# A vision tower on eight cores: transposed soft attention, 256-row units for router and experts, and a new plan

## The chip, the cores and the metric

One Trainium2 chip, all 8 NeuronCores, one program. Each core takes 8 of the 64 images; weights are repeated on every core and the cores don't talk to one another. The metric is the device time of the slowest core in microseconds.

## The reference, cut to what matters

```python
# tokens of an image: 196 patches of 768 numbers -> 192 channels; 1 class token; positions
tokens = concat([class_token, patches @ W_map.T + b_map]) + positions          # 197 x 192
x = (tokens - mean(tokens)) / sqrt(var(tokens) + eps) * ln_w + ln_b            # over the image
q, k, v = per_head(x, Wq, Wk, Wv) + biases                                     # 12 heads of 16
h = tokens + softmax(q @ k.T / 4) @ v
h = concat([cls_tok, h])                                                       # 198 x 192
# fixed-point attention: every product rounded to a grid of 2**-8 in 16 bits, no softmax
x = qfix(layernorm(h), 32, 16)
q, k, v = [qfix(x @ qfix(w).T + qfix(b), 16, 8) for w, b in qkv]
h = h + qfix(concat_heads(qfix(qfix(q @ k.T, 16, 8) @ v, 16, 8)) @ qfix(wp).T + qfix(bp), 32, 8)
# two of eight experts for each row
x = layernorm(h)
probs = softmax(x @ router_w.T + router_b)
top, ids = top_k(probs, 2)
h = h + sum((top / (sum(top) + 1e-9)) * (x @ expert_w[ids].T + expert_b[ids]))
```

## The kernel before

An image is 198 rows (one spare row, the class token's place and 196 patches) in two tiles of 99 rows (T), rows on the partitions. For each image `step_table` lists some 150 small steps in the stages load, embed, soft, qkv, fixed, route and experts, each with the engines that can do it, a cost in ns, the steps that it waits for and, for a TensorE step that fills PSUM, the step that empties it. The class `Plan` runs this list once in Python, when the kernel is built: it places each step on an engine and a PSUM tile by cost, latency and a rank (image number times STAGGER, the rest of the chain, a constant BACK of the stage), and its order is then written out for each engine. So up to three images are under way at once, and each engine's queue is in strict order. PSUM is split by kind: two G tiles (one bank), two S tiles (two banks, the scores), two T tiles (bf16 flips).

- load, embed: the patches (XT) and W_map are split in fp32r parts, high and low (`patches_high`, `patches_low`, L543 and L546), multiplied in three passes (L806 to L808), and tokens are taken up by VectorE with their row sums (`tokens_kept`, L1239). After the norm the rows are turned (`rows_turned`), and q, k (L865) and v (L874) are float32 products.
- soft: q and k are split in three bf16 parts and laid in stacks of 96 numbers a head (stackA; `float_high_part` L1044, `float_residue` L1262, L1267, `float_low_part` L546). For each of 6 pairs of heads the stack is turned by 8 flips (L794), copied to stA (L543), and multiplied for the maxima (L923). VectorE takes the negated row maxima (L1273), splits them in three bf16 parts in four small steps (`maxima_split`, L1286 to L1292); these are turned and copied to rows 96 to 98 of stA, and a second score product (L940) gives scores less maxima for the exponentials (L1113). Two pairs' results go through the product with v (L961), a flip back and the division.
- qkv, fixed: the same in fixed point, through int16 copies. Its scores (L951) are products of 64 rows, of two heads in the two halves of stB.
- route, experts: per image, H2 is normed (bnC, x3), turned and split (xTC). A float32 router product (L1005, L1006) and 23 small VectorE steps make the gates (`gates`, L1415 to L1472); 8 groups of five products (`five_products`, L844 to L848), one for a tile and a pair of experts, are added with their gates by VectorE (L1491).
- setup: one load of W_map, then the patches, addends, and the rest; VectorE quantises three weights in twelve passes (`quantised`, L1213 to L1216), and W_b and W_e are split in high and low parts by whoever the plan names.

Of the kernel before, what the change touches and what calls it, by code (L numbers as in the profile page):

```python
# [7 lines left out]
F32 = mybir.dt.float32  # L28
# [9 lines left out]
W = 192  # L38
# [12 lines left out]
SLOTS_A, SLOTS_B = 6, 4  # L51
SKA, SKB = SLOTS_A * DH, SLOTS_B * DH
# [7 lines left out]
GATE_STEPS = 20  # L60


D_XT, D_TOK, D_STACK, D_V, D_H, D_H2, D_XTC, D_ACC, D_HM, D_PARTS = 2, 3, 2, 2, 3, 3, 3, 2, 2, 4

def step_table(images):
# [13 lines left out]
    add("load.x", "SP", 2500, f"load.high0-{D_XT} load.low0-{D_XT} load.high1-{D_XT} load.low1-{D_XT}")  # L81
    for k in (0, 1):
        either(f"load.high{k}", {"ACT": 590, "DVE": 370}, "load.x embed.ptok-1")
        either(f"load.low{k}", {"POOL": 1400, "DVE": 690}, f"load.high{k}")

    add("embed.ptok", "PE", 3760, "load.low0 load.low1 setup.low_map", "G", "embed.tok")
    add("embed.tok", "DVE", 470, f"embed.ptok setup.addend soft.H-{D_TOK}")
    add("embed.psum", "PE", 10, "embed.tok", "G", "embed.negmean")
    add("embed.negmean", "DVE", 70, "embed.psum")
    add("embed.sq", "ACT", 880, "embed.negmean")  # L90
    add("embed.psq", "PE", 10, "embed.sq", "G", "embed.var")
    add("embed.var", "DVE", 70, "embed.psq")
# [12 lines left out]
    add("embed.mid", "DVE", 470, "embed.resid")
    either("embed.mid2", {"DVE": 290, "ACT": 740}, "embed.mid")
    either("embed.low", {"POOL": 1600, "DVE": 870}, "embed.mid")
    add("embed.pv", "PE", 700, "embed.xT", "G", "embed.v")
    add("embed.v", "ACT", 520, f"embed.pv soft.pz2-{D_V}")

    for p in range(PAIRS):
        add(f"soft.pst{p}", "PE", 350, f"soft.pst{p - 1}" if p else "embed.mid2 embed.low setup.identb", "T", f"soft.st{p}")
        either(f"soft.st{p}", {"ACT": 720, "DVE": 480},
            f"soft.pst{p} " + (f"soft.psc{p - 3}" if p >= 3 else f"soft.psc{p + 3}-1"))
        add(f"soft.pmx{p}", "PE", 340, f"soft.st{p}" + (f" soft.pmx{p - 1}" if p else ""), "S", f"soft.mx{p}")
        add(f"soft.mx{p}", "DVE", 890, f"soft.pmx{p} " + (f"soft.n4_{p - 1}" if p else "soft.n4_5-1"))
        for n in range(1, 5):
            more = "" if n > 1 else (f" soft.pnm{p - 2}" if p >= 2 else f" soft.pnm{p + 4}-1")
            add(f"soft.n{n}_{p}", "DVE", 75, (f"soft.n{n - 1}_{p}" if n > 1 else f"soft.mx{p}") + more)
        add(f"soft.pnm{p}", "PE", 80, f"soft.n4_{p}", "T", f"soft.nm{p}")  # L120
        either(f"soft.nm{p}", {"DVE": 384, "ACT": 480}, f"soft.pnm{p}")
        add(f"soft.psc{p}", "PE", 340, f"soft.nm{p}" + (f" soft.psc{p - 1}" if p else ""), "S", f"soft.p{p}")
        zed = f"soft.pz{(p - 4) // 2}" if p >= 4 else f"soft.pz{(p + 2) // 2}-1"
        add(f"soft.p{p}", "ACT", 720, f"soft.psc{p} {zed} setup.low_map setup.bias1_b")
    for g in range(GROUPS):
        add(f"soft.pz{g}", "PE", 830, f"soft.p{2 * g} soft.p{2 * g + 1} embed.v" + (f" soft.pz{g - 1}" if g else ""), "G", f"soft.z{g}")
        either(f"soft.z{g}", {"ACT": 220, "DVE": 330}, f"soft.pz{g} " + (f"soft.pzt{g - 2}" if g >= 2 else f"soft.pzt{g + 1}-1"))
        add(f"soft.pzt{g}", "PE", 220, f"soft.z{g}", "G", f"soft.hm{g}")
# [12 lines left out]
    add("qkv.pxT", "PE", 340, "qkv.x2", "G", "qkv.xT")
    either("qkv.xT", {"ACT": 400, "DVE": 530}, "qkv.pxT qkv.low-1 qkv.high-1")
    either("qkv.high", {"DVE": 280, "ACT": 420}, "qkv.xT qkv.pv-1")
    either("qkv.low", {"POOL": 980, "DVE": 540}, "qkv.high")
    for t in (0, 1):
        add(f"qkv.pqk{t}", "PE", 820, "qkv.low setup.bias1_b" + (" qkv.pqk0" if t else ""), "G", f"qkv.qk{t}")
        add(f"qkv.qk{t}", "ACT", 370, f"qkv.pqk{t} qkv.mid-1")
    add("qkv.pv", "PE", 830, "qkv.pqk1", "G", "qkv.v")
    add("qkv.v", "ACT", 370, "qkv.pv qkv.vB-1")
    add("qkv.hq", "ACT", 730, f"qkv.qk0 qkv.qk1 fixed.pst5-{D_STACK}")  # L150
    add("qkv.hk", "ACT", 730, "qkv.hq")
    add("qkv.mid", "DVE", 470, "qkv.hk")
    either("qkv.mid2", {"DVE": 300, "ACT": 900}, "qkv.mid")
    add("qkv.vB", "ACT", 410, f"qkv.v fixed.pz2-{D_V}")

    for p in range(PAIRS):
        add(f"fixed.pst{p}", "PE", 175, f"fixed.pst{p - 1}" if p else "qkv.mid2 setup.identb", "T", f"fixed.st{p}")
        either(f"fixed.st{p}", {"ACT": 480, "DVE": 270}, f"fixed.pst{p} " + (f"fixed.psc{p - 2}" if p >= 2 else f"fixed.psc{p + 4}-1"))
        add(f"fixed.psc{p}", "PE", 340, f"fixed.st{p}" + (f" fixed.psc{p - 1}" if p else ""), "S", f"fixed.s{p}")
        add(f"fixed.s{p}", "ACT", 720, f"fixed.psc{p} " + (f"fixed.f{p - 2}" if p >= 2 else f"fixed.f{p + 4}-1"))  # L160
        zed = f"fixed.pz{(p - 4) // 2}" if p >= 4 else f"fixed.pz{(p + 2) // 2}-1"
# [1498 lines left out]
```

## Time and profile before

| | |
|---|---|
| median of 2 runs | 410.75 us (410.64 to 410.87) |
| the profiled execution's own time | 408.19 us |
| its span, slowest core | 406.4 us |
| spans of the 8 cores | 390.2 to 406.4 us |
| mean granted TensorE clock, slowest core | 0.886 |

The page and the views are of that one execution, on core 0. PE is TensorE's matmuls, PEld its weight loads, DVE VectorE, ACT ScalarE, POOL GpSimd, SP the engine that issues the DMAs. A row of a group names line, engine, operation, output and inputs, shape and count, then busy time and the mean of one. Matmuls overlap, so the busy time of a group over its count says more than the mean of one. PEclk is the granted share of full clock.

### The profile page before, as it was taken

How to read it: one execution, taken by the hardware profiler on the slowest of the kernel's cores; microseconds unless marked ns; L12 is line 12 of the kernel's file. 1: busy time of each engine (PE TensorE's matmuls, PEld its weight loads, DVE VectorE, ACT ScalarE, POOL GpSimd, SP SyncE). 2: the span in 40 equal slices, each digit the busy share in tenths (PEclk: the TensorE clock that was granted, in tenths of full speed). 3: DMA queues.
4: the chain of work that ended last, by engine and by line, in shares of the span. 5: the costliest groups of instructions: out<-in, count | busy, mean ns of one | idle time of the engine just before them, and what ended most of it. 6: DMA issues, size and time to landing. Idle time of an engine off the chain costs nothing.

```text
span 406.4 us, 9716 instructions; the slowest of 8 cores (390.2 to 406.4 us)
## 1 busy us (share of the span) xinstructions
PE 350.4 (86%) x3360; PEld 282.4 (69%) x3360; DVE 329.0 (81%) x1081; ACT 238.7 (59%) x423; POOL 79.3 (20%) x113
## 2 busy tenths in 40 slices
PE   0506669989899999999999999999999999998896
PEld 0406567769678777868878867787776787776664
DVE  7329986486847989999799795998977978888885
ACT  1104837533756897887987895897667866411100
POOL 7303340010301405403311402111101110001100
PEclk9955955566857999999999995999999999999999
DMA  7762220000100200000000000000000000000000
GB/s 185 206 206 65 62 52 9 0 2 2 33 30 2 62 2 2 2 2 2 2 2 2 2 2 2 2 1 2 2 17 2 2 15 2 17 17 0 17 16 29
DMA packets 10142, 10.95 MB, mean 27 GB/s; under 512 B 640, under 2 KB 9421, under 8 KB 9968
## 3 DMA queue, kind: packets, MB, share of 16 engines
q1 hardware_dynamic: 10096, 10.35, 9.2%
q8 instruction: 28, 0.46, 0.5%
q14 instruction: 18, 0.15, 0.1%
HBM read 9.13 MB, written 1.22 MB: 25 GB/s over the span
## 4 chain that ended last, share of the span: by engine, by line
PE 66%; DVE 18%; issue 6%; DMA 3%; SPq 3%; POOL 2%; ACT 2%; DVEq 0%; ACTq 0%; POOLq 0%
PE T L794 9%; PE G L961 9%; PE G L844 6%; PE S L923 5%; PE S L940 4%; PE G L990 4%; PE G L794 4%; PE G L865 3%; PE G L848 3%; PE G L847 3%; PE G L846 3%; PE G L845 3%; DVE acc L1491 3%; DMA clsrow<-cls_dram 3%; SPq L769 3%
## 5 line engine op out<-in xcount | busy, mean ns | idle before, releaser
L1273 DVE TENSOR_REDUCE nm<-S 99x4 f32<-99x792 f32 x48 | 46.9, 977 | 16.1 <-PE S L923 15.3
L1491 DVE SCALAR_TENSOR_TENSOR acc<-G,gate,acc 99x192 f32<-99x192 f32 x112 | 46.5, 417 | 7.4 <-PE G L848 4.5
L1113 ACT ACTIVATE PA<-S 99x800 f32<-99x800 f32 x48 | 39.9, 836 | 7.9 <-PE S L940 7.5
L543 ACT ACTIVATE stA<-T 3x400 bf16<-3x400 bf16 (+1 forms) x51 | 30.6, 602 | 23.1 <-PE T L794 22.6
L1044 ACT ACTIVATE S<-S 99x800 int16<-99x800 f32 x48 | 39.7, 835 | 6.8 <-PE S L951 6.6
L806 PE MATMUL G<-W_map_high,XT_high 128*99 128x192 f32 x96 | 27.3, 285 | 13.3 <-POOL xTC_low L1561 13.2
L794 PE MATMUL T<-identb,stackA 100*96 100x100 bf16 x384 | 30.3, 232 | 3.0 <-DVE stackA L546 1.4
L794 PEld LDWEIGHTS T<-identb,stackA 100*96 100x96 bf16 x384 | 27.8, 145 | 6.5 <-issue 5.0
L543 DVE COPY stA<-T 96x800 bf16<-96x800 bf16 (+1 forms) x45 | 23.0, 511 | 10.7 <-PE T L794 9.7
L940 PE MATMUL S<-stA 99*99 99x200 bf16 x192 | 29.1, 281 | 2.2 <-ACT stA L543 1.8
L923 PE MATMUL S<-stA 96*99 96x198 bf16 x192 | 29.6, 285 | 0.0
L844 PE MATMUL G<-We_high,xTC_high 128*99 128x384 f32 x64 | 25.1, 392 | 4.4 <-DVE acc L1491 3.7
L806 PEld LDWEIGHTS G<-W_map_high,XT_high 128*99 128x99 f32 x96 | 18.7, 195 | 13.4 <-issue 13.2
L961 PE MATMUL G<-PA,vA 99*32 99x200 f32 x384 | 26.6, 388 | 1.4 <-DVE acc L1491 0.6
L807 PE MATMUL G<-W_map_low,XT_high 128*99 128x192 f32 x96 | 26.7, 279 | 0.0
L808 PE MATMUL G<-W_map_high,XT_low 128*99 128x192 f32 x96 | 26.7, 278 | 0.0
L940 PEld LDWEIGHTS S<-stA 99*99 99x99 bf16 x192 | 20.4, 142 | 8.2 <-ACT stA L543 3.5
L923 PEld LDWEIGHTS S<-stA 96*99 96x99 bf16 x192 | 21.6, 147 | 4.9 <-issue 2.5
L961 PE MATMUL G<-SB,vB 99*32 99x200 f32 x384 | 23.0, 349 | 0.0
L848 PE MATMUL G<-We_low,xTC_low 97*99 97x384 f32 x64 | 21.7, 339 | 0.0
L546 POOL TENSOR_TENSOR xTC_low<-xTR,xTC_high 128x198 fp32r<-128x198 f32 (+1 forms) x14 | 8.7, 642 | 66.4 <-ACT xTC_high L543 45.7
L847 PE MATMUL G<-We_high,xTC_high 128*99 128x384 f32 x64 | 21.6, 337 | 0.0
(197 smaller groups left out, 959.5 us busy)
## 6 DMA issues: line engine op xcount, KB each, us to landing
XT<-x_dram SPq DMA_DIRECT2D x8, 588.0 KB, 5.6
SB<-w_e_dram SPq DMA_DIRECT2D x1, 1536.0 KB
out_dram<-acc SPq DMA_DIRECT2D x8, 148.5 KB
PA<-wmap_dram SPq DMA_DIRECT2D x1, 576.0 KB, 4.4
PA<-w_b_dram SPq DMA_DIRECT2D x1, 576.0 KB
Wp<-w_p_dram SPq DMA_DIRECT2D x1, 288.0 KB
Wa<-w_a_dram SPq DMA_DIRECT2D x1, 218.2 KB
addend<-pos_dram SPq DMA_DIRECT2D x1, 148.5 KB
```

Of the source, the lines that this page charges most:

```text
L543: return nc.scalar.activation(dst, src, ACT.Copy) if self.key == "ACT" else nc.vector.tensor_copy(dst, src)
L794: return nc.tensor.matmul(dst, src, eye_, start=True, stop=True, is_transpose=True)
L806: mm(dst, x_high[:, c, rows], w_high[:, c, columns], start=(c == 0), stop=False)
L844: mm(dst, x_high[:, 0, rows], w_high[:, 0, columns], start=True, stop=False)
L848: return mm(dst, x_low[0:B_LOW + 1, 1, rows], w_low[0:B_LOW + 1, 1, columns], start=False, stop=True)
L923: last = mm(s[0:T, h, t * ROWS:(t + 1) * ROWS], stA[0:SKA, p % 3, 0, h, t * TP:t * TP + T], keys, start=True, stop=True)
L940: last = mm(s[0:T, h, t * 2 * TP:(t + 1) * 2 * TP], st[:, 1, h, t * TP:t * TP + T], st[:, 0, h, :], start=True, stop=True)
L961: last = mm(b[32 * j:32 * j + 32, 0:2 * TP], v[:, t, 4 * g + j, :], weights[0:T, pair, j % 2, t, :], start=(t == 0), stop=(t == 1))
L1044: return nc.scalar.activation(dst, src, ACT.Copy, scale=scale)
L1113: nc.scalar.activation(PA[0:T, (PAIRS * i + p) % D_PARTS].rearrange("p h c r -> p h (c r)"), bank(f"soft.psc{p}", i)[0:T, :, 0:4 * TP], AC ...
L1273: v.tensor_reduce(nm[:, p % 2, :].rearrange("p (h t) -> p h t", h=2), bank(f"soft.pmx{p}", i)[0:T, :, 0:2 * ROWS].rearrange("p h (t r) -> ...
L1491: v.scalar_tensor_tensor(acc[:, d, t, :], bank(f"experts.pe{u}", i)[0:T, e * W:(e + 1) * W], gate[:, i % D_XTC, t, 2 * q + e:2 * q + e + 1 ...
```

## The change

1. Soft attention without stacks. The normed tokens are written with 32 columns a head (`xp`) and turned as 128-row groups of four heads. A product with placed weights (Wqk, 64 rows and 128 columns for two heads) gives q and k already transposed, in slots. ScalarE copies the high part (fp32r, `soft.hi`), VectorE makes high and low parts in place (`soft.q`, `soft.k`: high times -1 or 0 plus the product). The scores are fp32r products of 64 rows, heads in the two halves of the array. The maxima go in two parts (one copy, one subtraction for a group of 4 heads), three flips of maxima for an image in float32 (four instructions each) and two copies each.
2. Weights: wmap, patches and their parts in two halves, each with its own semaphore; W_b, w_p, b_p, b_b quantised by ScalarE through int16; the soft weights placed by 12 small products; W_e, w_r, b_e loaded after the patches of image 3.
3. PSUM: one pool of four G and two S tiles, no T.
4. Router and experts on units of 2 x 128 rows: the H2 rows of all images, one after the other, are moved by DMA to rows2 (`move.rows`); 1584 rows make seven units, the last of 48 rows. The router's 8 columns stand in We ahead of the first two experts.
5. Gates by comparing all pairs of logits (8 x 8 in bf16): 13 steps and copies of the logits, for a unit.
6. Plan: new costs, an overlap of engines, a price for a change of tiling (SWITCH, STAY), a constant for every step (EXTRA); where a TensorE step that fills PSUM has spare time ahead of it in the plan, products of `ones` are issued into its tile first, and 40 at the start.

```diff
-D_XT, D_TOK, D_STACK, D_V, D_H, D_H2, D_XTC, D_ACC, D_HM, D_PARTS = 2, 3, 2, 2, 3, 3, 3, 2, 2, 4
+D_XT, D_TOK, D_STACK, D_V, D_H, D_H2, D_ROWS, D_XTC, D_ACC, D_HM, D_PARTS, D_HIGH = 2, 3, 2, 2, 3, 2, 3, 2, 2, 2, 4, 2
...
+            def qk_float(i, g):
+                pe.wait_ge(*done("embed.xT1" if g == 2 else "embed.xT0", i))
+                b = vacant(f"soft.pqk{g}", i)
+                for s in (0, 1):
+                    for pair in (0, 1):
+                        rows = slice(pair * PART, (pair + 1) * PART)
+                        last = mm(b[:, pair, s * ROWS:(s + 1) * ROWS], Wqk[rows, g, s, :], xTA[rows, g, :],
+                                  start=True, stop=True)
+                last.then_inc(pe_done["soft"], 1)
...
+                columns = slice(s * ROWS, (s + 1) * ROWS)
+                v.scalar_tensor_tensor(stA[:, g, s], hiA[:, (GROUPS * i + g) % D_HIGH, :, columns], low_rows[:, s:s + 1],
+                                       bank(f"soft.pqk{g}", i)[:, :, columns], ALU.mult, ALU.add)\
+                    .then_inc(dve_done["soft"], 1)
...
+                for t in (0, 1):
+                    for h in (0, 1):
+                        rows = slice(h * PART, (h + 1) * PART)
+                        last = mm(s[0:T, h, t * ROWS:(t + 1) * ROWS], stA[rows, g, 0, pair, tile_rows(t)],
+                                  stA[rows, g, 1, pair, :], start=True, stop=True)
...
+            def rows_to_units(i):
+                sp.wait_ge(*done("fixed.H2", i))
+                for t, p, n, u, tile, q in runs_of(i):
...
+                    sp.dma_start(rows2[q:q + n, u % D_ROWS, tile, :], H2[p:p + n, i % D_H2, t, :])\
+                        .then_inc(rows_moved[i % D_H2], 16)
...
+                first, n = (NE + 2 * q * W, 2 * W) if q else (0, NE + 2 * W)
+                five_products(vacant(f"experts.pe{u}", i)[:, 0:n], xTC_high[:, d], xTC_low[:, d], We_high, We_low,
+                              unit_rows(t), slice(first, first + n)).then_inc(pe_done["experts"], 1)
...
+            def kept_streaming(step, i, fillers):
+                if fillers and step in kind:
+                    b = vacant(step, i)
+                    spare = b[0:T, 0, 0:T] if kind[step] == "S" else b[0:T, 0:T]
+                    for _ in range(fillers):
+                        mm(spare, ones[:], ones[:], start=True, stop=True)
...
+                here, other = (logits[:, 0:n].unsqueeze(axis).to_broadcast([RT, n, NE, NE]) for axis in (3, 2))
+                v.tensor_tensor(dst[:, 0:n], other, here, op).then_inc(dve_done["experts"], 1)
...
+                v.scalar_tensor_tensor(kept[:, 0:n], ahead[:, 0:n], 1.5, exps[:, 0:n], ALU.is_lt, ALU.mult)\
+                    .then_inc(dve_done["experts"], 1)
...
+    FILLER, KEPT_FREE, FILLED = 170.0, 100.0, 1.0
+    SWITCH, STAY, LEAN = 95.0, 8423.76, {"DVE": 266.82}
+    STAGGER, WINDOW = 32768.95, 100.0
...
+        return max(0, int((self.spare[step, image] - self.KEPT_FREE) * self.FILLED / self.FILLER))
```

## Rows read from the trace of the kernel before

**Rows 1.** Page, part 1: busy time, share of the span, instructions of each engine

```profile
PE 350.4 (86%) x3360; PEld 282.4 (69%) x3360; DVE 329.0 (81%) x1081; ACT 238.7 (59%) x423; POOL 79.3 (20%) x113
```

**Rows 2.** Stretches: length, busy time (instructions) of PE, PEld, DVE, ACT, POOL, clock, DMA

```profile
0.00:60.00 60.00, 24.54 (x177) 23.59 (x178) 41.61 (x58) 18.84 (x36) 23.82 (x47) 0.75 0.47 127
140.00:240.00 100.00, 95.75 (x1182) 78.11 (x1181) 90.35 (x306) 85.15 (x152) 24.24 (x25) 1.00 0.01 4
60.00:406.40 346.40, 325.88 (x3184) 258.83 (x3182) 287.39 (x1025) 219.90 (x387) 55.47 (x66) 0.91 0.03 10
```

**Rows 3.** The five stretches at the lower clock, same columns: the second, the sum

```profile
51.00:85.10 34.10, 30.72 (x213) 25.99 (x214) 22.87 (x57) 18.86 (x34) 4.65 (x5) 0.50 0.07 19
sum 92.20, PE 74.94 PEld 61.88 DVE 58.07 ACT 43.33 POOL 12.01; mean PE 14.99 PEld 12.38 DVE 11.61 ACT 8.67 POOL 2.40
```

**Rows 4.** The start, timeline and (xn) chain: start, length, instruction, idle before

```profile
18.08 0.25 PE L808 MATMUL G<-W_map_high,XT_low 128*99 128x192 f32 x1
...
27.94 0.76 DVE L1213 TENSOR_SCALAR PA<-PA 128x1152 f32<-128x1152 f32 x1 [14.31 <-DMA clsrow<-cls_dram]
...
31.66 0.56 DVE L1239 SCALAR_TENSOR_TENSOR tok<-G,addend 99x384 f32<-99x384 f32 x1
...
37.27 0.62 DVE xn L1256
...
65.93 0.84 ACT L1113 ACTIVATE PA<-S 99x800 f32<-99x800 f32 x1 [1.31 <-PE S L940]
```

**Rows 5.** TensorE's groups, 140 to 240 us: count, busy us, mean ns, idle before

```profile
L940 PE MATMUL S<-stA 99*99 99x200 bf16 x80 | 10.5, 253 | 1.0 <-ACT stA L543 0.6 <-DVE nm L1273 0.2
L794 PE MATMUL T<-identb,stackA 100*96 100x100 bf16 x152 | 10.1, 209 | 0.8 <-DVE stackA L543 0.6 <-DVE nms L1292 0.2
L951 PE MATMUL S<-stB 64*99 64x200 bf16 x80 | 7.3, 265 | 0.2 <-ACT PA L1113 0.2
L794 PE MATMUL T<-identb,nms 100*3 100x100 bf16 x80 | 6.8, 207 | 0.0
L865 PE MATMUL G<-Wa,xTA 97*99 97x192 f32 x24 | 4.7, 331 | 0.1
L794 PE MATMUL G<-ident,x 99*128 99x99 f32 x20 | 2.7, 259 | 0.6 <-DVE x L1353 0.6
L874 PE MATMUL G<-Wa,xTA 97*99 97x96 f32 x16 | 1.8, 254 | 0.0
```

**Rows 6.** TensorE by PSUM tile over the span, stretches view: G, S, T

```profile
0.00:406.40 406.40, 256.56 (x2016) 0.89 0.10 27
0.00:406.40 406.40, 75.33 (x576) 0.89 0.10 27
0.00:406.40 406.40, 63.70 (x768) 0.89 0.10 27
```

**Rows 7.** Stretches view: last 20 us with all engines; xTR on TensorE alone

```profile
380.00:400.00 20.00, 19.71 (x95) 13.88 (x94) 17.31 (x64) 0.22 (x1) 0.05 (x1) 1.00 0.08 23
0.00:406.40 406.40, 8.77 (x64) 0.89 0.10 27
```

**Rows 8.** VectorE's groups by shape over the span

```profile
L1491 DVE SCALAR_TENSOR_TENSOR acc<-G,gate,acc 99x192 f32<-99x192 f32 x112 | 46.5, 417 | 7.4 <-PE G L848 4.5
L543 DVE COPY stA<-T 96x800 bf16<-96x800 bf16 x32 | 18.2, 567 | 8.1 <-PE T L794 7.7
L1286 DVE CAST nms<-nm 99x4 bf16<-99x4 f32 x48 | 11.1, 232 | 0.4
L546 DVE TENSOR_TENSOR stackA<-qkA,stackA 99x768 bf16<-99x768 f32 x7 | 7.9, 1133 | 0.0
L1262 DVE TENSOR_TENSOR qkA<-qkA,stackA 99x768 f32<-99x768 f32 x8 | 7.6, 956 | 0.1
L1239 DVE SCALAR_TENSOR_TENSOR tok<-G,addend 99x384 f32<-99x384 f32 x8 | 4.4, 552 | 0.1
L1442 DVE TENSOR_REDUCE total<-eq 99x2 f32<-99x16 f32 x8 | 1.3, 163 | 0.0
```

More of the change, by code:

```diff
@@ L150, in step_table @@
[L150 to L161, printed above, removed]
-        either(f"fixed.f{p}", {"DVE": 490, "ACT": 860}, f"fixed.s{p} {zed} setup.bias1_e")
@@ L188, in step_table @@
-    for u in range(NE):
-        add(f"experts.pe{u}", "PE", 820, f"experts.pe{u - 1}" if u else "route.low setup.bias1_e", "G", f"experts.acc{u}")
-        add(f"experts.acc{u}", "DVE", 770, f"experts.pe{u} " + (
-            f"experts.acc{u - 2}" if u >= 2 else f"route.gate{GATE_STEPS - 1} experts.out-{D_ACC}"))
+        add(f"load.x{k}", "SP", 2700, f"load.high{k}-{D_XT} load.low{k}-{D_XT} setup.addends@1 setup.rest@2")
+        either(f"load.high{k}", {"ACT": 690, "DVE": 770}, f"load.x{k} embed.ptok1-1")
@@ new lines, in step_table @@
+    either("route.xT", {"ACT": 610, "DVE": 700}, "route.pxT route.high-1 route.low-1")
+    either("route.high", {"DVE": 440, "ACT": 640}, f"route.xT experts.pe7-{D_XTC}")
+    either("route.low", {"POOL": 1500, "DVE": 770}, "route.high")
+    for u in range(NE):
+        add(f"experts.pe{u}", "PE", 960, f"experts.pe{u - 1}" if u else "route.low setup.bias1_e", "G", f"experts.acc{u}")
+        add(f"experts.acc{u}", "DVE", 850, f"experts.pe{u} " + (
+            f"experts.acc{u - 2}" if u >= 2 else f"experts.gate experts.out-{D_ACC}"))
@@ new lines, in step_table @@
+    either("experts.ahead", {"POOL": 350, "DVE": 240}, "experts.above experts.first")
+    add("experts.count", "DVE", 250, "experts.ahead")
+    add("experts.kept", "DVE", 190, "experts.count experts.exp")
+    add("experts.all", "DVE", 190, "experts.exp")
+    add("experts.both", "DVE", 190, "experts.kept")
+    add("experts.den", "DVE", 190, "experts.both experts.all")
+    add("experts.rec", "DVE", 190, "experts.den")
+    add("experts.gate", "DVE", 190, f"experts.rec experts.acc{NE - 1}-{D_XTC} experts.acc{NE - 2}-{D_XTC}")
@@ L243 @@
[L243 to L261 removed]
+    return by_image, by_unit, once
@@ L468, in tower @@
[L468 to L473 removed]
+        raw_heads = hiA[0:HC + 1].bitcast(F32).rearrange("p n h r -> p (n h r)")
@@ L476, in tower @@
+        table = [step for steps in step_table(images) for step in steps]
+        kind = {name: fills for name, _, fills, _, _ in table if fills}
+        emptied_by = {name: by for name, _, _, by, _ in table if by}
+        plan = Plan(images, BANKS)
         stages = ("setup", "load", "embed", "soft", "qkv", "fixed", "route", "experts")
+        units = units_of(images)
         pe_done, act_done, dve_done, pool_done = (
@@ new lines, in maxima_high @@
+            def maxima_high(self, i, g):
+                for p in (2 * g, 2 * g + 1):
+                    self.wait(f"soft.mx{p}", i)
+                if g >= 2:
+                    self.wait(f"soft.pnm{g - 2}", i)
+                elif i:
+                    self.wait(f"soft.pnm{g + 1}", i - 1)
+                if i == 0 and g == 0:
+                    self.engine.wait_ge(consts_made, CONSTS)
+                whole, high, _ = maxima_parts(i, g)
+                self.copy(high.bitcast(F32R), whole).then_inc(engine_done[self.key]["soft"], 1)
@@ L932, in maxima_turned @@
                 last.then_inc(pe_done["soft"], 1)
             def scores_soft(i, p):
[L936 to L941 removed]
+                g, pair = p // 2, p % 2
@@ L1038, in _ @@
                     pe.wait_ge(*need)
-                run[name](i, *k)
+                if (step, i) != plan.order["PE"][0]:
+                    kept_streaming(step, i, plan.fillers(step, i))
+                run[step if step in run else name](i, *k)
         @block.scalar
```

1233 lines of the change are left out of this document (680 added, 553 removed).

## The prediction

> **What bounds the kernel now.** I read the busy shares first, then the granted clock, then the first 60 us, and last the groups of each engine. TensorE is busy 350.4 us of 406.4, VectorE 329.0, ScalarE 238.7 [rows 1]. The stretches show where TensorE's idle 56.0 us lie: 35.5 in the first 60 us and 20.5 in the 346.4 us behind, where it is busy 94% and VectorE 83% [rows 2]. So from 60 us on TensorE is the limit, with VectorE close behind. In five stretches the granted clock is 0.50 (the 1.2 GHz level) and TensorE is busy 74.94 us there [rows 3]; half of that, 37.5, is what the lower level costs. At the upper level the work is 350.4 - 37.5 = 312.9 us.
>
> The start has a fault of order. The token products of image 0 end at 18.3, but VectorE stands in front of the quantising of weights until their last load lands (14.31 us idle) and takes up the tokens only at 31.66; ScalarE's first exponentials come at 65.93 [rows 4].
>
> **The change on TensorE.** I count instructions; a float32 product is two of them (8 for q and k per image where the code has 4). Spacings are busy time over count in the full-clock stretch [rows 5]. Per image these go: 48 flips of the soft stacks at 66 ns (3.19 us), 48 of the two score products at 131 (6.30), 24 flips of the maxima at 85 (2.04), 8 of q, k at 196 (1.57), 8 of v at 112 (0.90): 14.00 us.
> These come: 24 for transposed q, k, each 64 rows deep in pairs on two halves of the array; 48 score products of the same kind; 12 for v at 112 (1.35); 12 float32 flips of the maxima at 135 (1.62); 2 more flips of the tokens (0.27). No row shows a float32 or fp32r product on half the array. The nearest is the fixed scores, two 64-row halves of the same stB tile: 91 ns against 131 for a whole-height product of equal width, 0.70 of it. With that, q, k cost 24 x 137 = 3.29 and scores 48 x 91 = 4.38, in all 10.91 us, 3.09 less per image. Ends: if halves share nothing, 4.70 and 6.30, in all 14.24 (0.24 more); if a pair costs one and v goes by its 64 columns instead of 96, 2.35, 3.15 and 0.90, in all 8.29 (5.71 less).
> Groups overlap at their seams: the three kinds of PSUM tile add up to 395.6 us for 350.4 busy [rows 6], so I take 0.89 of sums made this way: -22.0 us for 8 images (ends +1.7 and -40.7).
>
> The Trainium skill, page TensorE: Matmul & The Clock Gate, Part 3 (Packing small matmuls), has matmuls in different row groups run at the same time, with starts some 4 ns apart. By it the lower end, -40.7, is right. The 0.70 of the fixed scores agrees that they overlap, not that a pair costs one.
>
> Experts: near the end 95 instructions take 19.71 us, 1.04 us for a group of five [rows 7]. 1584 rows make six units of 256 and one of 48, so 6 x 8 + 4 = 52 groups instead of 64: -12.5. The moving width stays at 384, so I leave the price; if it grew with the 128 columns held instead of 99, 52 groups would cost 69.9 instead of 66.6, +3.3. The router's products go (8.77 us, 0.89 of it: -7.8) [rows 7]; its 8 columns ride with the first pair. Placing the soft weights by products: +2 (24 instructions near 0.1 each). Full-clock work after: 312.9 - 22.0 - 12.5 - 7.8 + 2.0 = 272.6 us.
>
> **The clock.** Small products without use ("fillers"), 40 at the start and more in planned gaps, keep TensorE streaming. Between 51.0 and 85.1 it was busy 30.72 of 34.10 us and still got the lower level [rows 3], so gaps alone don't explain the level. I keep 7 of the 37.5 us; the ends are 0 and 37.5. The same page, Part 4, says that transposes don't count as busy for the clock. In that stretch the soft flips were a good part of the stream, and 48 + 24 of them per image become 12; by the rule all 37.5 would come back. The trace fits it but doesn't separate it from gaps. The time by it is 316.
>
> **The start.** The map and patches come in halves, so I put the first token product at 12 instead of 13.2 us and its end at 15.5. The quantising moves to ScalarE, two passes through int16, and no longer stands ahead of the tokens on VectorE; the loads of the experts' weights are issued behind image 3, so their splitting leaves the start as well. From tokens to normalised ones took 6.2 us (31.66 to 37.89) [rows 4]. Then flip, copy, product, high part, q, k, maxima product, two maxima, two splits, flips, two copies, product, with durations like those of [rows 5, 8] and a hop at each: 9.5. First exponentials at about 31 instead of 66 us. TensorE did 30 us of work before them and will do 11, so idle falls from 35.5 to 20. The later 20.5 I keep: four G tiles instead of two G and two T, steps measured anew, and VectorE nearer its limit pull different ways. Idle after: 40.5 (ends 30 and 60).
> Span: 272.6 + 7 + 40.5 = 320.1, with the 1.8 us around it 321.9, against the profiled execution's own 408.19. The median shown, 410.75, is 0.6% above that; I forecast **323 us** in its terms.
>
> **VectorE.** Leaves [rows 8]: 32 soft copies 18.2; the maxima's split, 11.1 and three more steps of 48 at the 163 ns of a small step, 34.5; the stack's low part, residue and cast 7.9, 7.6 and, at the tokens' 0.55 for each image, 4.4; 23 gate steps x 8 x 163 ns, 30.0; 24 of 128 expert sums, 10.0; quantising 5.5: 118. Comes: 48 passes for q, k over 396 columns at 0.57 (tokens' 0.552 for 384), 27.4; 48 small splits, 9.5; more of the maxima's copies, 8.9; 13 gate steps x 7 at about 0.2, 18: 64. Net -54, at 0.89 -48: 281 us, so about 261 in the 289 us behind the start, 90%. ScalarE, at 238.7 us, loses more copies than it gains and is not near. The move of H2 rows by DMA, one or more per half image on SP's queue, adds a landing of a few us ahead of each unit; the experts' groups of the unit before cover it (8 us a unit). Without the cover, in the tail, it costs 3. SP waits for H2 before it issues the move; behind it in SP's queue stand the results and the patches of later images, which have a second XT buffer, an image's time, as slack.
>
> **Rivals.**
> 1. VectorE becomes the bound: 261 us at 85% instead of 90% take 307 behind 31: 340. For it: 281 us barely below TensorE's work. Against: 90.35 of 100 us were reached between 140 and 240 [rows 2].
> 2. The pairs share the array wholly (18.7 less): 304. For it the rule above; against it the 0.70.
> 3. The clock stays as it is (30.5 more): 353. For it the 30.72 busy us at 0.50; against it the fillers.
> 4. The halves share nothing (23.7 more): 347. Against it [rows 5].
> 5. Slower than before: the fillers. Each is two float32 instructions over 99 columns, 0.2 us at the price of v's 96 (2 x 112 ns x 0.89), is issued ahead of the wait for the step's data, and so delays real work whenever the gap turns out shorter than planned. From (408 - 322) / 0.2 = 430 fillers with work waiting behind them, near one for every step that fills a bank, the change gains nothing; at 500 it takes 422 us. For it: the count follows a plan, not the chip. Against it: only gaps of the plan are filled, and before these are 56 us in all.
>
> **Chances.** Forecast 0.48 (own range 308 to 336); rival 1 0.17, rival 2 0.17, rival 3 0.08, rival 4 0.06, rival 5 0.04. Range 296 to 355: it holds the values of the first four rivals; what lies beyond it (two of them together, the ends of the idle time, rival 5) I put at 2 in 10. About 2% is what a measurement can tell: faster 0.95, same 0.02, slower 0.03.
>
> **What would show it.** First exponentials near 31 us; TensorE's work without fillers near 273 us at full clock; soft scores in pairs with spacings near 91 ns; 52 groups of experts at 1.04; clock above 0.95 in the mean; VectorE near 281 us. Wrong it would be if real products wait behind fillers, if VectorE's gaps close while TensorE's open, or if the exponentials start past 45 us.

## The result and the profile after

The changed kernel takes **348.31 us** (median of 11 runs, 346.69 to 349.93) where the kernel before takes 410.61 (median of 10). The ratio is 0.8485, 95% interval 0.8461 to 0.8508: faster by 15%. The prediction said 323.0 with a range of 296 to 355. The direction and the range held, the forecast itself was 25 us too low. The ratios and their intervals, here and below, are taken over the executions in which the cores of neither die fell behind the other's; the medians are over all. The profiled execution took 348.18 us with a span of 346.4 on core 1, against the 320.1 of the predicted sum.

First the busy shares of the page, beside [rows 1].

```profile
PE 323.1 (93%) x3252; PEld 263.2 (76%) x3252; DVE 275.9 (80%) x760; ACT 224.9 (65%) x431; POOL 73.3 (21%) x122
```

VectorE is at 275.9 us (281 was forecast). TensorE shows 93% busy, but that holds the fillers, so the next two views belong together: three stretches of core 1 with all engines, and then the same stretches for the filler line alone (columns as in [rows 2]).

```profile
0.00:60.00 60.00, 54.70 (x561) 48.65 (x561) 42.44 (x82) 35.16 (x67) 26.98 (x60) 0.94 0.47 134
60.00:300.00 240.00, 227.66 (x2358) 177.07 (x2359) 201.26 (x566) 180.89 (x344) 42.08 (x55) 0.96 0.05 14
300.00:346.40 46.40, 40.74 (x340) 37.45 (x340) 32.16 (x114) 8.81 (x21) 4.26 (x9) 0.96 0.06 18
```

```profile
0.00:60.00 60.00, 16.69 (x144) 15.50 (x144) 0.94 0.47 134
60.00:300.00 240.00, 1.74 (x12) 1.28 (x12) 0.96 0.05 14
300.00:346.40 46.40, 15.29 (x146) 15.09 (x146) 0.96 0.06 18
sum 346.40, PE 33.72 PEld 31.86; mean PE 11.24 PEld 10.62
```

A filler is no work, so TensorE is "not at work" for idle plus fillers: 60 - 54.70 + 16.69 = 22.0 us in the start, 240 - 227.66 + 1.74 = 14.1 in the middle, and 46.4 - 40.74 + 15.29 = 20.9 in the last 46 us. The last row reads 88% busy, and 15.29 of its 40.74 busy us are fillers.

The third view is the clock: the stretches of core 1 at 0.50 (the 1.2 GHz level), beside [rows 3], and the three slices just ahead of the second and third of them.

```profile
18.70:25.50 6.80, 6.50 (x36) 5.87 (x37) 2.93 (x6) 3.73 (x6) 0.00 (x0) 0.50 0.43 108
63.10:69.90 6.80, 6.80 (x48) 5.18 (x46) 6.74 (x12) 4.08 (x11) 0.77 (x1) 0.50 0.16 47
141.60:151.80 10.20, 10.20 (x73) 7.22 (x71) 6.09 (x18) 4.72 (x12) 1.53 (x3) 0.50 0.00 0
...
sum 30.60, PE 30.21 PEld 24.15 DVE 19.97 ACT 16.09 POOL 2.85; mean PE 6.04 PEld 4.83 DVE 3.99 ACT 3.22 POOL 0.57
```

```profile
59.60:63.10 3.50, 2.58 (x26) 1.95 (x24) 2.89 (x7) 3.38 (x7) 3.28 (x5) 0.99 0.00 0
134.80:138.20 3.40, 2.26 (x34) 1.52 (x32) 3.12 (x13) 2.94 (x5) 1.94 (x3) 1.00 0.01 2
138.20:141.60 3.40, 1.98 (x28) 1.39 (x29) 2.39 (x8) 1.36 (x4) 1.25 (x2) 0.99 0.02 5
```

Half of 30.21 us, 15.1, is what the lower level costs on the slowest core; before it was 37.5. Ahead of these falls TensorE has gaps; in the low stretches themselves it is busy nearly all the time, 30.21 of 30.60 us.

That half is rather too much (perhaps because some waits shrink while TensorE is slow; this was not traced). Two cores of this one execution show it (span and mean granted clock):

```profile
core 1: 346.4 us, clock 0.956
core 2: 338.3 us, clock 0.990
```

Core 1 has 15.1 us of such loss and core 2 has 3.4. The losses differ by 11.7 us, the spans by 8.1, about 0.7 of it.

Last the end of the kernel, the timeline of core 1 (start, length, instruction, idle before).

```profile
313.29 0.34 PE L1052 MATMUL G<-We_high,xTC_high 128*128 128x384 f32 x1
313.80 0.55 DVE L1578 SCALAR_TENSOR_TENSOR H<-o,H 99x384 f32<-99x384 int32 x1
314.17 0.34 PE L1052 MATMUL G<-We_high,xTC_high 128*128 128x384 f32 x1
314.37 3.10 SPq L951 DMA_DIRECT2D rows<-H  x4
318.85 0.62 DVE L1508 BATCH_NORM_STATS2 bnC<-rows 128x6 f32<-128x192 f32 x2 [1.38 <-DMA rows<-H]
322.60 1.11 PE L1002 MATMUL G<-ident,x 128*128 128x128 f32 x4 [1.77 <-DVE x L1595]
326.68 0.43 PE L1052 MATMUL G<-We_high,xTC_high 128*128 128x392 f32 x1
332.15 0.18 DVE L1665 TENSOR_TENSOR gate<-kept,den 128x16 f32<-128x16 f32 x1
```

The last image's H2 is complete at 314.35 (end of the second line). The move takes until 318.85 (4.5 us), the norm until 322.60 (3.8), flip, copy and split until 326.68 (4.1), the products, logits and 13 gate steps until 332.33 (5.7), and then come the sums of the last two units, 14 us. The products of the unit before have run out at 316.8: until 332 TensorE has 16 instructions for units 5 and 6 and else only fillers. In [rows 7] it was busy 19.71 of 20 us this near the end, with 95 instructions of real work.

### The profile page after: what moved, and what is told of

Read it like the earlier page. It is cut to its first block, busy times and chain, and to the rows that moved or that the text cites. A ratio compares the mean times of both kernels' runs of the same rounds, so it can differ in the third digit from the quotient of the medians.

```text
span 346.4 us, 9218 instructions; the slowest of 8 cores (338.3 to 346.4 us)
## 1 busy us (share of the span) xinstructions
PE 323.1 (93%) x3252; PEld 263.2 (76%) x3252; DVE 275.9 (80%) x760; ACT 224.9 (65%) x431; POOL 73.3 (21%) x122
## 3 DMA queue, kind: packets, MB, share of 16 engines
q1 hardware_dynamic: 8251, 11.56, 11.6%
## 4 chain that ended last, share of the span: by engine, by line
PE 35%; DVE 9%; issue 5%; DMA 3%; ACT 3%; POOL 1%; SPq 0%; DVEq 0%; ACTq 0%; POOLq 0%
PE G L1180 5%; PE G L1002 4%; PE G L1052 4%; DMA rows<-H 3%; PE G L1056 3%; PE G L1054 3%; PE G L1055 3%; PE G L1242 3%; PE G L1053 3%; PE G L1209 2%; PE S L1076 2%; DVE acc L1685 2%; PE S L1169 2%; PE S L1135 1%; PE S L1158 1%
## 5 line engine op out<-in xcount | busy, mean ns | idle before, releaser
L1479 DVE TENSOR_REDUCE nm<-S 99x4 f32<-99x788 f32 x48 | 45.9, 970 | 3.2 <-PE S L1135 2.9
L1313 ACT ACTIVATE PA<-S 99x792 f32<-99x792 f32 x48 | 39.2, 830 | 6.7 <-PE S L1158 5.8
L1685 DVE SCALAR_TENSOR_TENSOR acc<-G,gate,acc 128x192 f32<-128x192 f32 x91 | 37.1, 415 | 4.5 <-PE G L1056 2.4
L1466 DVE SCALAR_TENSOR_TENSOR stA<-hiA,Wa,S 128x396 fp32r<-128x396 f32 x48 | 29.3, 619 | 5.5 <-ACT hiA L1268 5.0
L1242 PE MATMUL G<-ones 99*99 99x99 f32 x288 | 31.8, 269 | 1.1 <-POOL ones L1771 1.1
L1242 PEld LDWEIGHTS G<-ones 99*99 99x99 f32 x288 | 30.1, 184 | 2.4 <-POOL ones L1771 1.1
L1076 PE MATMUL S<-xTA,Wa 64*128 64x198 f32 x192 | 24.7, 384 | 0.5 <-DVE nm L1479 0.3
L1180 PE MATMUL G<-PA,vA 99*32 99x198 f32 x384 | 22.3, 345 | 2.0 <-DVE hm L1501 1.0
L1268 ACT ACTIVATE hiA<-S 128x792 fp32r<-128x792 f32 x24 | 19.9, 829 | 5.7 <-PE S L1076 5.1
L1158 PE MATMUL S<-stA 64*99 64x198 f32 x192 | 19.2, 286 | 3.5 <-DVE nm L1479 2.6
L1052 PE MATMUL G<-We_high,xTC_high 128*128 128x384 f32 (+1 forms) x52 | 21.3, 410 | 0.7 <-DVE acc L1685 0.2
L1135 PE MATMUL S<-stA 64*99 64x198 f32 x192 | 18.6, 283 | 2.6 <-ACT PA L1313 1.6
```

The source lines that it names most:

```text
L1052: mm(dst, x_high[:, 0, rows], w_high[:, 0, columns], start=True, stop=False)
L1076: last = mm(b[:, pair, s * ROWS:(s + 1) * ROWS], Wqk[rows, g, s, :], xTA[rows, g, :], start=True, stop=True)
L1158: last = mm(s[0:T, h, t * ROWS:(t + 1) * ROWS], stA[rows, g, 1, pair, tile_rows(t)], stA[rows, g, 0, pair, :], start=True, stop=True)
L1180: last = mm(b[32 * j:32 * j + 32, 0:n], v[:, t, 4 * g + j, :], weights[0:T, pair, j % 2, t, :], start=(t == 0), stop=(t == 1))
L1242: mm(spare, ones[:], ones[:], start=True, stop=True)
L1268: return nc.scalar.activation(dst, src, ACT.Copy, scale=scale)
```

## The experiments

One table first. "Lost to clock" is half of TensorE's busy time in the stretches at 0.50, worked out core by core from the profiled execution as above, given for its slowest core. "Net span" is a core's span less its own such loss, the median of eight cores: about what the program would take at the upper level. Because the loss is counted too high, cores that lose more have a shorter net span (in after 331.2 us on core 1, 334.9 on core 2), so differences of one to three us in this column, between kernels that lose differently, show nothing. All times in us.

| kernel | median of the runs | lost to clock | net span |
|---|---|---|---|
| before | 410.6 | 37.5 | 373.9 |
| after | 348.3 | 15.1 | 333.4 |
| e1_no_fillers | 352.1 | 16.9 | 331.9 |
| e2_one_half | 388.4 | 39.1 | 351.4 |
| e3_early_move | 342.7 | 11.9 | 329.1 |
| e4_half_maxima | 340.8 | 6.8 | 331.2 |
| e5_one_pass_tokens | 355.5 | 30.2 | 323.7 |
| e6_gap_fillers | 343.3 | 6.8 on core 6 (15.0 on core 7, see below) | 334.7 |
| e7_plain_plan | 365.2 | 27.1 | 337.9 |
| e8_before_late_rest | 417.7 | 44.4 | 375.0 |
| e9_products_for_flips | 347.4 | 13.6 | 334.7 |
| p5_tail_plan | 340.6 | 14.5 | 326.2 |
| p5_gap_fillers | 338.2 | 4.9 | 330.5 |

The theory after the first look was A: behind the start, what is missing is the wait chain of the last units and the clock. Its rivals were B, VectorE is the bound, and the fillers (rival 5 of the prediction).

**Fillers.** e1_no_fillers:

```diff
-    FILLER, KEPT_FREE, FILLED = 170.0, 100.0, 1.0
+    FILLER, KEPT_FREE, FILLED = 170.0, 100.0, 0.0
...
-        FIRST_CONSTS, ONES_MADE, FIRST_FILLERS = len(fills), 2, 40
+        FIRST_CONSTS, ONES_MADE, FIRST_FILLERS = len(fills), 2, 0
```

> The kernel after without any filler (its 302 instructions, 33.7 us of TensorE, of which only 1.7 us lie between 60 and 300 us). Theory A (the missing 25 us are the wait chain of the last units and the clock; fillers stand in idle time): the time stays at 348 or rises to 355 as the start loses its upper clock level. Rival 5 of the prediction (fillers delay real work): it falls below 342. If the fillers make the clock, it rises above 360.

352.05 us (ratio 0.8587, 0.8559 to 0.8614), 3.7 more. Rival 5 falls: without fillers the time should have dropped, and it rose. That they delay next to nothing shows where losses are alike: e1's cores lose 11.6 to 17.0 us and have a median net span of 331.9 us, core 1 of after loses 15.1 and has 331.2. And they bring back some clock in the start: before 60 us core 0 of e1 loses 7.7 us, core 1 of after 3.3.

**The end.** e3_early_move changes the last image's wait and source (and in the plan the same dependency):

```diff
-                sp.wait_ge(*done("fixed.H2", i))
+                sp.wait_ge(*done("soft.H0" if last else "fixed.H2", i))
+                source = H[:, i % D_H] if last else H2[:, i % D_H2]
...
```

> The rows of the last image are moved as soon as its soft attention is added (its fixed attention is still computed, but is left out of the rows that the experts see), so that its fixed attention can run while the last two units are normalised and gated. Theory A: TensorE does no real work for about 21 of the last 46 us; the fixed attention of one image covers a good part of it, and the time falls by 8 to 14 us, to 334 to 340. Theory B (VectorE is the bound, since not one of its instructions goes): 345 to 350.

342.73 us, 5.6 less, of which the net span gives 4.3. It lies between the theories. The last stretch shows why it is not more: on core 2 it is 41.0 us long with 36.03 busy instead of 46.4 with 40.74 busy, but the work now done there is missed in the middle (between 60 and 300 us core 0 of e3 has 6.7 us of fillers, after 1.7 on core 1). Covering the end gives 4 us this way, not 15.

**Which engine bounds the middle.** e4_half_maxima takes 20 us from VectorE, e5_one_pass_tokens 16.5 from TensorE:

```diff
-                v.tensor_reduce(nm[:, (GROUPS * i + g) % 2, pair], scores[:, :, :, 1:], AX.X, ALU.max, negate=True)\
+                v.tensor_reduce(nm[:, (GROUPS * i + g) % 2, pair], scores[:, :, :, 1:T], AX.X, ALU.max, negate=True)\
```

```diff
                 for c in range(chunks):
-                    mm(dst, x_high[:, c, rows], w_high[:, c, columns], start=(c == 0), stop=False)
-                    mm(dst, x_high[:, c, rows], w_low[:, c, columns], start=False, stop=False)
-                    last = mm(dst, x_low[:, c, rows], w_high[:, c, columns], start=False, stop=(c == chunks - 1))
+                    last = mm(dst, x_high[:, c, rows], w_high[:, c, columns], start=(c == 0), stop=(c == chunks - 1))
```

> Row maxima over the first 98 of 197 keys only, so VectorE has 48 x about 0.42 = 20 us less work; all else stays. Theory B (VectorE bound, rival 1): the time falls by 14 to 20 us, to 328 to 334. Theory A (TensorE bound in the middle, a chain of waits at the end): it falls by 0 to 5 us, as the maxima stand in the start's chain and here and there in a wait of TensorE: 343 to 348.

> The tokens are computed from the high parts alone: the two correction passes are left out, 192 of 288 products at 86 ns = 16.5 us of TensorE; no other engine does less. Theory A (TensorE bound until the last image's rows are moved): the time falls by 11 to 17 us, to 331 to 337. Theory B: 0 to 5 us, 343 to 348. If both engines share the bound, it falls by 5 to 10.

e4: 340.83 us, 7.5 less, which lies between the two theories. e5: 355.51 us, **7.2 more with 16.5 us of TensorE's work gone**; nobody expected that. The stretches at 0.50 of e5's slowest core add up to this (same view and columns as above):

```profile
sum 61.30, PE 60.30 PEld 48.30 DVE 42.75 ACT 32.44 POOL 17.69; mean PE 8.61 PEld 6.90 DVE 6.11 ACT 4.63 POOL 2.53
```

60.30 us busy at the lower level cost 30.2, twice what they cost before the edit. So the time has two parts, and only apart do they make sense. In net span e5 gains 9.7 us, e4 2.2. The 9.7 is flattered by e5's greater loss; where losses are nearest (core 1 of after, 15.1 and 331.2; core 0 of e5, 19.7 and 323.8) it is 7.4. So TensorE is the bound, for 7 to 10 of 16.5 us, and VectorE hardly. In the clock it is the other way round: e4 gains 8.3 and e5 loses 15.1. e5's TensorE has more gaps (idle 31.8 of 352.4 us on its core 2, 23.3 of 346.4 on core 1 of after). In e4 it isn't idle less in all (between 60 and 300 us 12.5 us on core 1, after 12.3), but elsewhere. In the stretch that leads to the fall at 141.6 in after, core 1 of e4 is busy throughout (columns as above):

```profile
134.00:142.00 8.00, 8.00 (x103) 5.97 (x105) 6.56 (x21) 6.04 (x15) 2.11 (x3) 1.00 0.01 2
```

Theory A's line on the bound holds, B falls, and a theory C comes up: waits of TensorE close together, short as they are, bring the lower level.

**The gaps ahead of the falls.** For C the view to read is the timeline of TensorE, those lines with idle before them. Ahead of the fall at 141.6 on core 1 they are two:

```profile
136.17 0.90 PE L1180 MATMUL G<-PA,vA 99*32 99x198 f32 x16 [1.02 <-DVE hm L1501]
139.62 0.46 PE L1002 MATMUL G<-ident,zA 128*99 128x128 f32 x2 [1.55 <-DVE zA L651]
```

e6_gap_fillers puts fillers there by name of the step:

```diff
     def fillers(self, step, image):
-        return max(0, int((self.spare[step, image] - self.KEPT_FREE) * self.FILLED / self.FILLER))
+        more = {("soft.pnm0", 1): 2, ("soft.pmx2", 1): 2, ("soft.pmx4", 1): 2, ("soft.pz2", 3): 4, ("soft.pzt2", 3): 6}.get((step, image), 0)
+        return more + max(0, int((self.spare[step, image] - self.KEPT_FREE) * self.FILLED / self.FILLER))
```

> The kernel after with 16 more fillers (0.22 us each) put into five gaps of TensorE just ahead of where its granted clock fell: soft.pnm0, soft.pmx2 and soft.pmx4 of image 1 (gaps of 0.6 us near 53, 56 and 61 us), soft.pz2 and soft.pzt2 of image 3 (gaps of 1.0 and 1.55 us near 135 and 138 us). No other work changes. Theory C (waits of TensorE bring the lower level, and that is where 15 us on the slowest core go): the falls at 61 to 70 and 138 to 152 us vanish on most cores, the excess of the slowest core drops from 15 to under 8 us, the time to 339 to 344. If the level falls for another reason, the falls stay and the time is 347 to 351.

The median is 343.31 us. Three of the four runs are at 342.1 to 343.4 (after: 346.69 to 349.93); the fourth, the profiled one, took 349.7 with one core behind the rest, so the ratio's interval is wide (0.8283 to 0.8581) and alone settles nothing. Of the other seven cores none has the fall at 138 to 152 any more, and two have the one at 61 to 70. Core 6, the slowest of them, has this at 0.50:

```profile
62.60:69.40 6.80, 6.80 (x50) 5.10 (x46) 6.73 (x12) 3.98 (x10) 0.69 (x1) 0.50 0.15 44
165.00:168.40 3.40, 3.40 (x29) 2.17 (x26) 3.25 (x9) 2.31 (x4) 0.00 (x0) 0.51 0.00 0
318.60:322.00 3.40, 3.40 (x24) 3.40 (x22) 1.27 (x4) 1.10 (x2) 0.43 (x1) 0.51 0.00 0
```

3.5 us of fillers took away 8 of loss there and gave at most 1.3 back in net span. But core 7, the slowest of all, still loses 15.0 us and still falls in the later place. The stretch, and the timeline just ahead of it:

```profile
134.50:141.40 6.90, 6.86 (x48) 5.38 (x48) 3.40 (x9) 1.77 (x3) 2.48 (x3) 0.51 0.01 4
134.54 1.65 PE L1243 MATMUL G<-ones 99*99 99x99 f32 x8 [0.92 <-DVE hm L1502]
```

The fillers of soft.pz2 are written to that step's own PSUM tile, and so wait for hm as the step itself does: the gap of 1.02 us stays as one of 0.92, and only the gap of 1.55 behind it is filled. In after six cores of eight fall between 134 and 152 us, here one. So C is supported at the later place, on one profiled execution; at 61 to 77 the fall mostly moved and shortened.

**Flips.** e9_products_for_flips tests the other explanation of the level.

```diff
-                g = vacant(f"fixed.pst{p}", i)[:].bitcast(BF16)
+                g = vacant(f"fixed.pst{p}", i)
...
-                        last = flip(g[:, o:o + TP], src, identb[0:TP, 0:TP])
+                        last = mm(g[:, o:o + TP], src, identb[0:TP, 0:TP], start=True, stop=True)
```

> The kernel after with the 192 flips of the fixed stacks (11.9 us of TensorE, spread over all images) made as plain products with the same bf16 unit matrix, written as float32 (the same values; the copies behind them read 4 bytes instead of 2). Theory D (by the Trainium skill, TensorE: Matmul & The Clock Gate, Part 4, transposes don't count as busy for the clock): TensorE's stretches at 1.2 GHz behind 60 us mostly vanish, the excess of the slowest core falls from 15 to under 7 us, and the time to 338 to 343. Theory C (waits of TensorE bring the lower level): the time stays at 346 to 351, or rises by 1 to 3 us with slower copies.

347.38 us (ratio 0.8467, 0.8421 to 0.8513) against 348.31: the same. On core 1 the falls stand at 64.0, 142.5 and 169.8, where they stood at 63.1, 141.6 and 168.9. Turning these 192 flips into plain products moved nothing, so for them the rule of the Trainium skill on transposes (TensorE: Matmul & The Clock Gate, Part 4) explains none of the level; the other flips, some 250 instructions on `ident`, were not tried.

**Halves of the array.** e2_one_half, in all three products (q and k; scores for the maxima; soft scores):

```diff
-                        rows = slice(h * PART, (h + 1) * PART)
+                        rows = slice(0, PART)
```

> Both products of each pair (q and k, the scores for the maxima, the soft scores) read the upper 64 rows, so they run on one half of the array; the second head's or pair's data are left out. Instructions, waits and other engines are the same. If the two halves overlap as the step 0.70 had it, a score product goes from 82 ns to about 130 and one of q and k from 120 to 160 or more: 384 x 0.05 + 192 x 0.05 = 29 us more of TensorE, the time 365 to 378. If pairs gain little from the halves (rival 4), 346 to 352.

The runs took 378 to 389 us; the second head's or pair's data are left out of what this kernel computes. Because the clock differed much between them, the groups say more than the time: first core 1 of after, then core 0 of e2 (one of its four shortest).

```profile
L1076 PE MATMUL S<-xTA,Wa 64*128 64x198 f32 x192 | 24.7, 384 | 0.5 <-DVE nm L1479 0.3
...
L1158 PE MATMUL S<-stA 64*99 64x198 f32 x192 | 19.2, 286 | 3.5 <-DVE nm L1479 2.6
L1135 PE MATMUL S<-stA 64*99 64x198 f32 x192 | 18.6, 283 | 2.6 <-ACT PA L1313 1.6
```

```profile
L1076 PE MATMUL S<-xTA,Wa 64*128 64x198 f32 x192 | 40.0, 353 | 0.2
L1158 PE MATMUL S<-stA 64*99 64x198 f32 x192 | 28.5, 275 | 0.6 <-DVE rden L1494 0.3 <-DVE stA L1466 0.2
L1135 PE MATMUL S<-stA 64*99 64x198 f32 x192 | 26.6, 266 | 0.6 <-ACT PA L1313 0.3
```

The three groups grow from 62.5 to 95.1 us, 32.6 for the 29 expected; the net span grows by 18.0: 10 us of idle time are gone (13 instead of 23 on a core), and the rest is in seams that I did not trace. Core 1 of after and core 0 of e2 spend different parts of these groups at the lower level, so the price of one is better taken outside the low stretches, from the start of a group to the start of what follows, less idle time: a score product takes 82 to 83 ns in two halves (core 2 of after) and 121 to 123 in one (core 0 of e2), 0.68 of it, where the prediction took 0.70 from the fixed scores. For q and k it is 104 against 181, 0.57. Rival 4 falls.

Inside a group of eight score products the two of a pair start 3 to 5 ns apart and the pairs 90 to 95, which in e2 is the distance from one product to the next. So a pair does cost one there, as the Trainium skill has it (TensorE: Matmul & The Clock Gate, Part 3). What keeps the whole at 0.68 is the ends of a group, and most groups have only two pairs: from the first pair to the second it is mostly 140 to 170 ns, and from the last product to another kind of instruction mostly 176 to 186, in e2 as well. Rival 2 had the mechanism, but not its worth here.

**The order.** e7_plain_plan:

```diff
-    SWITCH, STAY, LEAN = 95.0, 8423.76, {"DVE": 266.82}
+    SWITCH, STAY, LEAN = 95.0, 0.0, {}
...
-        rank = {k: self.image_of(*k) * self.STAGGER - tail_of(k) + self.BACK[k[0].split(".")[0]] + self.EXTRA.get(k[0].rstrip("0123456789_"), 0.0)
+        rank = {k: self.image_of(*k) * self.STAGGER - tail_of(k) + self.BACK[k[0].split(".")[0]]
```

> The kernel after with its plan's measured part taken out: no EXTRA per step, no STAY (staying with one kind of tiling on TensorE) and no LEAN. Every instruction and buffer is the same, only the order differs. If the order matters as it does at the end of the kernel, TensorE's waits grow by 8 to 20 us and bring more of the lower clock level: 356 to 372. If the dependencies alone set the time, 346 to 351.

365.22 us (five runs, 364.53 to 370.63), 16.9 more, with every instruction but 12 of the 302 of the fillers the same: 4.5 in net span and 12 in the clock. Every core has at least three low stretches between 30 and 300 us.

**The start.** e8_before_late_rest changes one number in the kernel before:

```diff
-            ("W_map", "DMA", 2500, ""), ("addends", "DMA", 800, ""), ("rest", "DMA", 6000, "setup.addends"),
+            ("W_map", "DMA", 2500, ""), ("addends", "DMA", 800, ""), ("rest", "DMA", 20000, "setup.addends"),
```

> The kernel before with one number of its plan changed: the load of the remaining weights is taken to last 20 us instead of 6, so VectorE's quantising stands behind the tokens of image 0 in its order instead of ahead of them. If the start is a fault of order, as the prediction has it, the first exponentials come at 45 to 50 us instead of 66, TensorE's idle of the first 60 us falls by 10 to 15, and the time is 393 to 400. If the start's wait is only moved behind, 406 to 411.

417.7 us against 409.8 in the same comparison (ratio 1.028, 1.0137 to 1.0423): slower, which neither expectation had. In the profiles (core 4 of each) the first exponentials come at 57.1 instead of 66.3 us, so the order did what was wanted, by 9 us rather than 16 to 21. TensorE's idle in the first 60 us fell from 35.5 on the slowest core of before to 27.6 on that of e8 (8 us, not 10 to 15), but it came back between 60 and 140 us (11.0 instead of 5.1), and the clock took 7 more. An earlier start alone is worth nothing here: net span 375.0 against 373.9. The one edit also moves the quantising behind the tokens, and whether that is what is then waited for was not traced.

**A better plan.** p5_tail_plan has a third acc buffer (and one hm buffer fewer), and plan numbers that hold back products of units 3 and 4:

```diff
-D_XT, D_TOK, D_STACK, D_V, D_H, D_H2, D_ROWS, D_XTC, D_ACC, D_HM, D_PARTS, D_HIGH = 2, 3, 2, 2, 3, 2, 3, 2, 2, 2, 4, 2
+D_XT, D_TOK, D_STACK, D_V, D_H, D_H2, D_ROWS, D_XTC, D_ACC, D_HM, D_PARTS, D_HIGH = 2, 3, 2, 2, 3, 2, 3, 2, 3, 1, 4, 2
...
-        rank = {k: self.image_of(*k) * self.STAGGER - tail_of(k) + self.BACK[k[0].split(".")[0]] + self.EXTRA.get(k[0].rstrip("0123456789_"), 0.0)
+        rank = {k: self.image_of(*k) * self.STAGGER + self.LATER[self.image_of(*k)] - tail_of(k) + self.BACK[k[0].split(".")[0]] + self.EXTRA.get(k[0].rstrip("0123456789_"), 0.0)
```

> The kernel after with a third acc buffer for the experts' sums, one hm buffer instead of two to make room for it, and other numbers in its plan (EXTRA, BACK, STAY, LEAN and a shift of rank per image), chosen so that products of unit 4 and unit 3 are left for the time in which the last two units are normalised and gated. Theory A: TensorE's idle and filled time behind 300 us falls from 21 to about 12 us, and the time by 4 to 9 us, to 339 to 344, if the clock stays. Rival: the work held back lets waits grow before 300 us, and the clock falls there: 346 to 352.

340.63 us (ratio 0.8316, 0.8269 to 0.8362), 7.7 less than after. The last 39.5 us of core 0 and the fillers in them:

```profile
300.00:339.50 39.50, 34.41 (x224) 31.43 (x220) 33.76 (x124) 4.11 (x14) 4.55 (x10) 1.00 0.06 21
```

```profile
300.00:340.00 40.00, 7.66 (x72) 7.08 (x72) 0.99 0.06 21
```

39.5 - 34.41 + 7.66 = 12.8 us not at work instead of 20.9, as expected; the net span falls by 7.2. The clock did not improve (14.5), with falls near 53 to 80 and at 250. p5_gap_fillers then treats those:

```diff
+        more = {("soft.pnm0", 1): 4, ("soft.pmx2", 1): 4, ("soft.pmx4", 1): 2, ("soft.pzt0", 1): 2, ("soft.pnm2", 1): 6,
+                ("fixed.pst4", 5): 2, ("fixed.pst5", 5): 2, ("fixed.pz0", 5): 3}.get((step, image), 0)
```

> The kernel p5_tail_plan with 25 fillers (0.22 us each) put into its eight gaps ahead of where the granted clock fell: before soft.pnm0, soft.pmx2, soft.pmx4, soft.pzt0 and soft.pnm2 of image 1 (53 to 68 us) and before fixed.pst4, fixed.pst5 and fixed.pz0 of image 5 (244 to 247 us). Theory C (waits of TensorE bring the lower level): the two falls shorten or go, the excess of the slowest core drops from 14.5 to under 8 us, the time from 340.6 to 333 to 338. If the level falls for another reason, or the fillers delay what they stand before, 339 to 344.

338.23 us (337.10 to 339.44; p5_tail_plan 339.76 to 342.57). The ratio's interval, 0.8273 to 0.8422, does not separate the two, the ranges do; it lies a hair above the 333 to 338 expected. Core 7, slice behind the gaps, without and with the fillers:

```profile
250.40:260.60 10.20, 9.79 (x62) 6.48 (x66) 6.58 (x24) 4.60 (x8) 1.27 (x2) 0.50 0.01 2
```

```profile
250.00:260.00 10.00, 9.93 (x89) 8.56 (x88) 8.00 (x27) 4.72 (x9) 0.70 (x1) 1.00 0.01 2
```

The same slice holds 89 instructions instead of 62. No core shows the fall at 250 now, the mean clock of all cores is 0.983 or more, and the loss of the slowest is 4.9 us. Of these 9.6 us less 2.4 reach the time. The net span is 4.3 us longer, but part of that is the loss counted too high: core 3 of p5_tail_plan, with 3.4 us lost, has a span of 331.3 us, and cores 1 and 3 of p5_gap_fillers, with none, have 330.5 and 330.9. With 0.7 of a loss as its price, an estimate from the two cores of after, the 25 fillers (5.5 us of TensorE, not all of it in gaps) cost 2 us or so. Both versions beat after and before.

## Why the prediction was right, and where it was wrong

**The size of TensorE's work held, though two of its terms were off.** Predicted 272.6 us at the upper level; measured 323.1 - 33.7 (fillers) - 15.1 = 274.3, and 1.6 more since 3.3 us of the fillers ran at the lower level. The soft products came cheaper than 91 and 137 ns (82 and 104, 10 us in all), and the experts' groups too: where they follow one another they start 0.88 us apart (313.29 and 314.17 above), not 1.04. Against that the factor 0.89 for seams was too kind: the G and S groups of after add up to 259.5 + 76.8 = 336.3 us for 323.1 busy, 0.96. The right sum is in part luck.

**VectorE held**, 275.9 for 281, and rival 1 fell with e4.

**The start held in the idle time, not in its landmark.** 22.0 us not at work for the 20 predicted; the first exponentials came at 40.35, not 31. The tokens were taken up at 13.54, earlier than the 15.5 put for the end of their products, but from there to the exponentials it took 26.8 us instead of 15.7. That the idle time still came out is luck: TensorE was busy with real work for 19.9 us ahead of the exponentials (36.56 less 16.69 of fillers), not 11. e8 shows the landmark to be worth little: time won there came back as idle behind it.

**The step that failed is the tail**: "the experts' groups of the unit before cover it (8 us a unit). Without the cover, in the tail, it costs 3". Even these 3 us did not enter the sum. The later idle time was kept at the 20.5 of before and measured 35.0. The middle has 14.1 of it; the last 46 us have 20.9. The unit before is used up at 316.8 us, while the chain from H2 to the gates lasts until 332.3. The move itself took 4.5 of these 18; the rest is norm, split and gates, which the kernel before also had, but hidden under whole images of experts' products ([rows 7]). With units of 256 rows, both last units wait for the last image. p5_tail_plan shows that about 8 us of it can be had by another order with a third acc buffer (the two were not tried apart); e3 that earlier rows alone are worth 4. What is left, some 12 us, was not tried further.

**The clock term was mis-sized**: 7 us kept, 15.1 measured, 8 of the 25 us missing. The mechanism given was fillers. They do no harm and little good: only 12 of their 302 instructions lie between 60 and 300 us, because the plan saw no gaps where the chip had them, and e1 is only 3.7 us slower. The order counts for more: e7, with its fillers and the plain plan, loses 27.1 us. The sentence that "gaps alone don't explain the level", drawn from the 30.72 busy us of [rows 3], looked into the stretch at the lower level, where the gaps ahead of it are what goes with the fall (e6, p5_gap_fillers). It is right for how long the level stays: in e2, with 13 us of idle time instead of 23, it stayed for 20.5 to 37.5 us of unbroken work. What the Trainium skill has on transposes (TensorE: Matmul & The Clock Gate, Part 4) found no support in the flips that e9 tried.

Together: tail and later waits +14.5, clock +8.1, start +2.0, work +1.7, which is 346.4 - 320.1 = 26.3.

What stays open: why the eight cores of one execution, with the same program, get the level at different places (spans 338.3 to 346.4 us); what ends a stretch at the lower level, and what sets its length; where the start's chain lost 11 us; and how the gap fillers would do in the first 30 us, where core 1 lost 3.3.

## What to carry to other kernels

Split each time into a net span and a loss to the clock, core by core, before comparing two kernels: here an edit that removed work was slower by 7 us, and a rearrangement of nearly the same instructions was worth 17. Half of the busy time at the lower level counts the loss a little too high, so compare cores that lose alike. Count fillers as idle when reading a busy share, and put them where the trace shows a gap ahead of a fall, not where a plan expects one; a filler that waits for the same tile as the real step fills nothing. When rows are regrouped into larger units, look at what is left to run while the last unit's chain of small steps goes through.

## What the runs showed of the hardware

The lower level, once granted, stayed while TensorE was busy without a break: in e2_one_half, core 4, for 37.5 us.

```profile
70.80:108.30 37.50, 37.50 (x193) 30.34 (x191) 20.57 (x43) 17.18 (x35) 4.53 (x6) 0.50 0.06 17
```

And two fp32r products on the two halves of the array, 64 rows deep each, start 3 to 5 ns apart, and inside a longer group (after, core 2) the next pair starts 90 to 95 ns later, as one product does behind another on one half in e2_one_half; a DMA of four parts of 99 rows or less from one tile of SBUF to another took 4.5 us from the end of the producer to the consumer's start (after, core 1, 314.35 to 318.85).
